# A second attention moved from three bf16 parts to two rounded float32 parts, with heads paired in halves of the array

## Chip, core and metric

One core of one Trainium2 chip runs the whole program. Times are microseconds (us) on the device. The engines are TensorE (PE, and PEld for its weight loads), VectorE (DVE), ScalarE (ACT), GpSimd (POOL) and SyncE (SP, which issues the DMAs). The span is the time from the first to the last instruction of the profiled execution.

## The reference

Four sequences of 2,048 tokens, 256 channels, float32. Two layers: a normalisation with a gated recurrence and a routed attention of 4 heads of 64 channels, then a normalisation with a causal attention and a token-shifted feed-forward part. The change is in the causal attention of the second layer:

```
H, Dh = (16, 16)                      # 16 heads of 16 channels, S = 2048
scores = jnp.einsum('bhid,bhjd->bhij', Qh, Kh) / jnp.sqrt(Dh)
causal = jnp.tril(jnp.ones((S, S)))
scores = scores * causal - NEG_BIG * (1.0 - causal)
attn = jax.nn.softmax(scores, axis=-1)
vals = jnp.einsum('bhij,bhjd->bhid', attn, Vh)
x = x + vals.transpose(0, 2, 1, 3).reshape(B, S, d) @ W_o + b_o + feed_forward(xn)
```

## The kernel before

The program runs in stages, each a block with one instruction stream per engine: `constants`, `recurrence`, `route`, `project`, `attend0` (first attention), `between` (sums of the first layer, projections of the second, its feed-forward part), `attend1` (second attention) and `close`. Stages meet at a barrier; within one, engines are ordered by semaphores.

`between` handles 16 blocks of 512 tokens. It projects q and k into PSUM, and splits each of four 128x512 results (two of q, two of k) into three bf16 parts: ScalarE rounds the first (line 1126), VectorE subtracts it (`left`, line 1202) and rounds the second (line 1205), GpSimd subtracts again (line 1169). Six DMAs per block store the parts. TensorE's next products in the same PSUM banks wait for VectorE's remainder (`rest_h`).

`attend1` has 16 units, each with four heads (`G1`) of one sequence. For a unit SyncE loads six slices of 16 rows for q and six for k, so that one 96-row bf16 matmul gives the six part products of a score; row 96 of q holds minus the row's maximum, row 96 of k holds ones. The next unit's loads are issued at the start of the present one.

Maxima and scores are computed separately. A chunk (line 1409) is a 128-query tile of one head against up to 512 keys, in one of three banks (`chunk_ps`); VectorE takes the maximum over it, by a plain reduction (line 1527) or, on the diagonal, by one that adds the mask `upper` (line 1532). A unit has 160 chunks, and they run 88 chunks (22 groups) ahead of the scores. When a block of 512 queries has its maxima (`peaked`), TensorE turns them (line 1453), VectorE rounds them to bf16 (line 1543), and four DMAs write them into row 96 of q (line 1384).

A group is 128 keys against 512 queries for the four heads; a unit has 40, and on the diagonal they narrow to 384, 256 and 128 queries. For each head TensorE forms a transposed score (line 1438) in one of three banks (`score_ps`), which may be written again only when ScalarE has taken its exponential (line 1483) into a ring of 16. GpSimd clears what lies above the diagonal (line 1511). The products with V (line 1421) of the group before use four column parts of 32, one for each head, in one bank. V has ones beside it, so the same products give the sums. After a block ScalarE copies the bank (`u`, line 1490), TensorE turns it in four matmuls (line 1466) and VectorE divides (lines 1550 and 1553).

The order of TensorE's work in a group is written by hand: score 0, chunk 0, score 1, chunk 1, score 2, chunk 2, score 3, then turns of maxima that are due, the products of the group before, and chunk 3; turns of finished blocks follow. In the printed functions `at(d)` gives the unit `d` steps away, and `before` the score that last used the same bank.

Of the kernel before, what the change touches and what calls it, by code (L numbers as in the profile page):

```python
# [7 lines left out]
ALU = mybir.AluOpType  # L8
# [98 lines left out]
def constants(nc, ident, fold, upper):  # L107


    with ExitStack() as ctx:  # L110
# [5 lines left out]
        def _(e):  # L116
            e.memset(ident, 0.0).then_inc(cleared, 1)
            e.memset(fold, 0.0).then_inc(cleared, 1)
            e.memset(upper, 0.0).then_inc(cleared, 1)
            e.wait_ge(cleared, 3)  # L120
# [5 lines left out]
            e.affine_select(out=upper[:, BLOCK - P:], in_=upper[:, BLOCK - P:], compare_op=ALU.is_ge, fill=LOWEST, base=0,  # L126
                            pattern=[[-1, P]], channel_multiplier=1).then_inc(shaped, 1)
            e.wait_ge(shaped, 3)
            e.affine_select(out=fold, in_=fold, compare_op=ALU.not_equal, fill=1.0, base=-DH0,
                            pattern=[[-1, DH0]], channel_multiplier=1).then_inc(shaped, 1)  # L130
            e.wait_ge(shaped, 4)
# [757 lines left out]
def between(nc, x, o0, yT, W_o0, b_o0, Wq, Wk, Wv, bq, bk, bv, b_o1, W_r, W_k, W_v, mu_r, mu_k, ident, parts1, v1, base, passed):  # L889
# [11 lines left out]
    with ExitStack() as ctx:  # L901
# [20 lines left out]
        parts = sb("parts", [P, 2, 3, 4, BLOCK], BF16)  # L922
        left = sb("left", [P, 4, BLOCK])
# [18 lines left out]
        part_h, rest_h, part_m, part_l = sem("part_h"), sem("rest_h"), sem("part_m"), sem("part_l")  # L942
# [3 lines left out]
        WEIGHTS = 4 + 3 + 2 + 2 + 3  # L946
        block = ctx.enter_context(nc.Block())

        @block.sync
        def _(e):  # L950
# [12 lines left out]
            def body(at):  # L963
# [9 lines left out]
                if cur is not None:  # L973
                    s = cur
                    e.wait_ge(part_m, (s.t + 1) * 4)
                    e.wait_ge(part_l, (s.t + 1) * 4)
                    for a in range(3):
                        for r in range(2):
                            e.dma_start(at_step(parts_v, s.b)[s.q, a, r], parts[:, s.slot, a, 2 * r:2 * r + 2])\
                                .then_inc(parts_out[s.slot], 16)  # L980
# [8 lines left out]
            for slot in range(2):  # L989
                e.wait_ge(parts_out[slot], 16 * 6 * NBLK // 2)  # L990
                e.wait_ge(vs_out[slot], 16 * (H1 // G1) * NBLK // 2)
# [3 lines left out]
        def _(e):  # L995
# [50 lines left out]
            def body(at):  # L1046
# [29 lines left out]
                if cur is not None:  # L1076
# [3 lines left out]
                    e.wait_ge(rest_h, t * 4 + 2)  # L1080
                    e.wait_ge(mixed, (t + 1) * 2 * C)
                    columns(even_ps, turned_w[:, 1], mix[:, s.slot, 1], kf_ready)
                    e.wait_ge(rest_h, t * 4 + 4)
# [18 lines left out]
        def _(e):  # L1102
# [7 lines left out]
            def body(at):  # L1110
# [6 lines left out]
                if cur is not None:  # L1117
                    s, t = cur, cur.t
                    wait(e, parts_out[s.slot], s.turn * 16 * 6)
                    for o in range(4):  # L1120
# [5 lines left out]
                        e.activation(parts[:, s.slot, 0, o], src, ACT.Identity, bias=bias[:, o:o + 1]).then_inc(part_h, 1)  # L1126
# [24 lines left out]
        def _(e):  # L1151
# [4 lines left out]
            def body(at):  # L1156
# [7 lines left out]
                if cur is not None:  # L1164
                    s, t = cur, cur.t
                    wait(e, parts_out[s.slot], s.turn * 16 * 6)
# [21 lines left out]
        def _(e):  # L1188
# [7 lines left out]
            def split(s, o):  # L1196

                t = s.t
                e.wait_ge(part_h, t * 4 + o + 1)
                wait(e, part_l, (t - 1) * 4 + o + 1)  # L1200
                src = (even_ps, odd_ps)[o // 2][:, o % 2]
                e.scalar_tensor_tensor(out=left[:, o], in0=src, scalar=bias[:, o:o + 1], in1=parts[:, s.slot, 0, o],
                                       op0=ALU.add, op1=ALU.subtract).then_inc(rest_h, 1)
                e.wait_ge(rest_h, t * 4 + o + 1)
                e.tensor_copy(parts[:, s.slot, 1, o], left[:, o]).then_inc(part_m, 1)

            def body(at):
                nxt, cur = at(1), at(0)
                if cur is not None:
                    wait(e, parts_out[cur.slot], cur.turn * 16 * 6)  # L1210
# [77 lines left out]
def attend1(nc, parts1, v1, o1, ident, upper, passed):  # L1288
# [8 lines left out]
    R = 6 * DH1  # L1297
    Q_PARTS, K_PARTS = (0, 0, 1, 0, 2, 1), (0, 1, 0, 2, 0, 1)
    HV = 2 * DH1
    RING, BANKS, LEAD = 16, 3, 88  # L1300
    CBANKS = 3
# [4 lines left out]
    CHUNKS = [(q, j, h, kc) for q in range(QB) for j in range(S) for h in range(G1) for kc in range(q + 1)]  # L1306
    assert len(CHUNKS) == N and NG % 2 == 0
    CHUNK_END = [(LAST[q] + 1) * G1 for q in range(QB)]
# [5 lines left out]
    def after_maxima(g, lag):  # L1314

        return [(d, q) for d in (0, 1) for q in range(QB) if (CHUNK_END[q] - LEAD) // G1 - 1 + lag == g - d * NG]

    def chunk_at(x):

        return (0, x + LEAD) if x + LEAD < N else (1, x + LEAD - N)  # L1320

    MASKED = [sum(1 for q, kt in GROUPS[:g + 1] if kt >= S * q) * G1 for g in range(NG)]

    def same_bank_before(x, banks):

        return x - banks if x >= banks else max(y for y in range(N) if y % banks == x) - N

    before, chunk_before = ([same_bank_before(x, banks) for x in range(N)] for banks in (BANKS, CBANKS))

    def turns_before(at, g, after, lag):  # L1330

        t = [at(d).t - d for d in (-1, 0, 1) if at(d) is not None][0]
        ahead = sum(1 for x in range(g) for d, _ in after(x, lag) if d == 1)
        own = sum(1 for x in range(g) for d, _ in after(x, lag) if d == 0)
        behind = sum(1 for x in range(g, NG) for d, _ in after(x, lag) if d == -1)
        early = sum(1 for x in range(NG) for d, _ in after(x, lag) if d == 1)
        number = t * QB - behind + own + early + ahead
        return min(number, units * QB) if isinstance(number, int) else number
# [374 lines left out]
```

## Time and profile before

| | |
|---|---|
| device time, three runs | 4285.76, 4297.69, 4307.26 us (median 4297.69) |
| span of the profiled execution | 4287.0 us, of which that execution's own device time is not given apart; the median of the runs is 10.7 us more than this span |
| TensorE busy | 3941.9 us (92%) |
| VectorE busy | 3158.5 us (74%) |
| ScalarE busy | 2368.2 us (55%) |
| GpSimd busy | 1390.9 us (32%) |
| mean granted clock of TensorE | 0.955 |

Busy time of TensorE counts a matmul to its modelled end, and ends overlap the next start, so the distance between starts tells more than the duration. Line numbers are those of the functions printed above.

### The profile page before, as it was taken

How to read it: one execution, taken by the hardware profiler on the slowest of the kernel's cores; microseconds unless marked ns; L12 is line 12 of the kernel's file. 1: busy time of each engine (PE TensorE's matmuls, PEld its weight loads, DVE VectorE, ACT ScalarE, POOL GpSimd, SP SyncE). 2: the span in 40 equal slices, each digit the busy share in tenths (PEclk: the TensorE clock that was granted, in tenths of full speed). 3: DMA queues.
4: the chain of work that ended last, by engine and by line, in shares of the span. 5: the costliest groups of instructions: out<-in, count | busy, mean ns of one | idle time of the engine just before them, and what ended most of it. 6: DMA issues, size and time to landing. Idle time of an engine off the chain costs nothing. (4 is left out here: it accounts for less than half of the span.)

```text
span 4287.0 us, 81390 instructions
## 1 busy us (share of the span) xinstructions
PE 3941.9 (92%) x20496; PEld 1989.4 (46%) x20496; DVE 3158.5 (74%) x6537; ACT 2368.2 (55%) x4299; POOL 1390.9 (32%) x1837
## 2 busy tenths in 40 slices
PE   7576999999999999979996999999999999999998
PEld 3265555555555555557774233333333333333326
DVE  7655787777777777647775888887878787887851
ACT  7632555555555555523331466666667676676672
POOL 1100556565666656634442111111111111111110
PEclk9887999999999999989997799999999999999999
DMA  4366211122111311045545223323322122223207
GB/s 143 104 225 233 71 41 42 42 66 52 42 42 43 75 42 41 7 140 172 169 160 128 43 45 45 45 46 45 46 37 39 32 42 40 46 46 47 46 6 239
DMA packets 304725, 323.14 MB, mean 75 GB/s; under 512 B 135162, under 2 KB 253050, under 8 KB 296058
## 3 DMA queue, kind: packets, MB, share of 16 engines
q1 hardware_dynamic: 304250, 317.57, 30.3%
q8 instruction: 206, 3.38, 0.4%
q14 instruction: 269, 2.20, 0.2%
HBM read 182.89 MB, written 125.83 MB: 72 GB/s over the span
## 5 line engine op out<-in xcount | busy, mean ns | idle before, releaser
L1483 ACT ACTIVATE attend_probs<-attend_score_ps 128x512 f32<-128x512 f32 (+3 forms) x2560 | 1203.4, 541 | 653.9 <-PE attend_score_ps L1438 645.1
L1527 DVE TENSOR_REDUCE attend_part<-attend_chunk_ps 128x1 f32<-128x512 f32 x1536 | 991.2, 682 | 88.4 <-PE attend_chunk_ps L1409 84.7
L778 ACT ACTIVATE attend_probs<-attend_score_ps,attend_scale_u 128x512 f32<-128x512 f32 x1024 | 700.9, 688 | 539.6 <-PE attend_score_ps L736 497.6
L1409 PE MATMUL attend_chunk_ps<-attend_ks,attend_qs 96*128 96x512 bf16 (+3 forms) x2560 | 915.8, 365 | 76.5 <-DMA attend_v<-v 36.4
L1438 PE MATMUL attend_score_ps<-attend_qs,attend_ks 97*128 97x512 bf16 (+3 forms) x2560 | 892.5, 356 | 46.5 <-issue 22.7
L819 DVE TENSOR_REDUCE attend_part<-attend_chunk_ps 128x1 f32<-128x512 f32 x1024 | 675.1, 683 | 296.5 <-PE attend_chunk_ps L703 296.1
L801 POOL TENSOR_TENSOR attend_sum_p<-attend_sum_p,attend_probs 128x512 f32<-128x512 f32 x576 | 761.5, 1322 | 311.6 <-ACT attend_probs L778 272.5
L1511 POOL TENSOR_SCALAR_AFFINE_SELECT attend_probs<-attend_probs 128x128 f32<-128x128 f32 x1024 | 295.7, 292 | 1591.7 <-ACT attend_probs L1483 1569.7
L1532 DVE CUSTOM_DVE_ANT_0 attend_masked_out<-attend_chunk_ps,program_upper 128x128 f32<-128x128 f32 (+3 forms) x1024 | 490.6, 486 | 233.2 <-PE attend_chunk_ps L1409 217.3
L1409 PEld LDWEIGHTS attend_chunk_ps<-attend_ks,attend_qs 96*128 96x128 bf16 x2560 | 249.9, 98 | 856.5 <-DVE attend_part L1527 409.1
L1421 PE MATMUL attend_pv_ps<-attend_probs,attend_v 128*32 128x512 f32 (+3 forms) x5120 | 610.7, 549 | 0.5 <-POOL attend_probs L1511 0.5
L711 PE MATMUL attend_pv_ps<-attend_probs,attend_v 128*64 128x512 f32 x2048 | 495.9, 605 | 0.0
L736 PE MATMUL attend_score_ps<-attend_qa,attend_ka 96*128 96x512 f32 x1024 | 452.9, 442 | 9.0 <-issue 8.8
L703 PE MATMUL attend_chunk_ps<-attend_ka,attend_qa 96*128 96x512 f32 x1024 | 418.9, 414 | 26.9 <-DMA attend_v<-v 24.5
L736 PE MATMUL attend_score_ps<-attend_qb,attend_kb 97*128 97x512 f32 x1024 | 407.9, 398 | 0.0
L1438 PEld LDWEIGHTS attend_score_ps<-attend_qs,attend_ks 97*128 97x128 bf16 x2560 | 251.1, 99 | 219.0 <-ACT attend_probs L1483 60.2
L736 PEld LDWEIGHTS attend_score_ps<-attend_qa,attend_ka 96*128 96x128 f32 x1024 | 195.7, 191 | 199.9 <-issue 167.0
L703 PEld LDWEIGHTS attend_chunk_ps<-attend_ka,attend_qa 96*128 96x128 f32 x1024 | 198.9, 195 | 100.5 <-DVE attend_part L819 32.0
L801 POOL TENSOR_TENSOR attend_sum_p<-attend_probs 128x512 f32<-128x512 f32 x64 | 81.8, 1277 | 480.5 <-ACT attend_probs L778 302.9
L711 PEld LDWEIGHTS attend_pv_ps<-attend_probs,attend_v 128*64 128x64 f32 x2048 | 124.2, 136 | 232.2 <-issue 175.1
L832 DVE TENSOR_TENSOR attend_sum_v<-attend_sum_v,attend_probs 128x512 f32<-128x512 f32 x192 | 208.8, 1088 | 14.2 <-ACT attend_probs L778 10.0
L736 PEld LDWEIGHTS attend_score_ps<-attend_qb,attend_kb 97*128 97x128 f32 x1024 | 194.9, 190 | 23.1
(200 smaller groups left out, 4101.0 us busy)
## 6 DMA issues: line engine op xcount, KB each, us to landing
parts<-between_parts SPq DMA_DIRECT2D x96, 256.0 KB, 2.5
attend_qs<-parts SPq DMA_DIRECT2D x96, 256.0 KB, 8.2
attend_ks<-parts SPq DMA_DIRECT2D x96, 256.0 KB, 18.1
qk_hi<-project_hi SPq DMA_DIRECT2D x32, 512.0 KB, 4.2
qk_lo<-project_lo SPq DMA_DIRECT2D x32, 512.0 KB, 5.4
o<-attend_out SPq DMA_DIRECT2D x128, 128.0 KB, 2.0
v<-between_vs SPq DMA_DIRECT2D x64, 256.0 KB, 3.6
attend_v<-v SPq DMA_DIRECT2D x16, 1024.0 KB, 23.9
```

What stands on the lines that cost most here:

```text
L703: e.matmul(chunk_ps[:, x % CBANKS], qa[:, s.side, s.q * BLOCK + j * P:s.q * BLOCK + (j + 1) * P], ka[:, s.side, kc * BLOCK:(kc + 1) * BLOC ...
L711: e.matmul(pv_ps[half, :], v[:, s.side, x], probs[:, x % RING], start=(x < 2), stop=(x >= KT - 2))\
L736: mm = e.matmul(score_ps[:, x % BANKS], k_[:, cur.side, x * P:(x + 1) * P], q_[:, cur.side, cur.q * BLOCK:(cur.q + 1) * BLOCK], start=(hal ...
L778: e.activation(probs[:, x % RING], score_ps[:, x % BANKS], ACT.Exp, scale=scale_u[:, s.side:s.side + 1]).then_inc(exp_done, 1)
L801: e.tensor_tensor(sum_p[:], a, probs[:, x % RING], ALU.add).then_inc(added_p, 1)
L819: e.tensor_reduce(part[:, x // QB, x % QB:x % QB + 1], chunk_ps[:, x % CBANKS], AX.X, ALU.max).then_inc(chunk_read, 1)
L1409: e.matmul(chunk_ps[:, n % CBANKS, 0:width], qs[0:R, s.slot, h, tile:tile + P], ks[0:R, s.slot, h, kc * BLOCK:kc * BLOCK + width], start=T ...
L1421: mm = e.matmul(pv_ps[h * HV:(h + 1) * HV, off:], v[:, s.slot, kt, h * HV:(h + 1) * HV], probs[:, (g * G1 + h) % RING, off:], start=(kt == ...
L1438: e.matmul(score_ps[:, x % BANKS, off:], ks[:, cur.slot, h, kt * P:(kt + 1) * P], qs[:, cur.slot, h, q * BLOCK + off:(q + 1) * BLOCK], sta ...
L1483: e.activation(probs[:, x % RING, off:], score_ps[:, x % BANKS, off:], ACT.Exp, scale=DH1 ** -0.5).then_inc(exp_done, 1)
L1527: e.tensor_reduce(part[:, h, j, 1 + kc:2 + kc], src, AX.X, ALU.max).then_inc(chunk_read, 1)
L1532: e.tensor_tensor_reduce(masked_out[:, n % 2, 0:width], src[:, 0:width], upper[:, BLOCK - width:], 1.0, LOWEST, ALU.add, ALU.max, part[:, ...
```

## The change

The parts become two of rounded float32. In `between` ScalarE rounds the first (`hi`), VectorE's one subtraction writes the second (`lo`), and four DMAs of twice the size store them. The cast and GpSimd's subtraction go.

In `attend1` a head needs 3 x 16 = 48 rows and the row of maxima. Heads 0 and 2 lie in rows 0 to 63, heads 1 and 3 in rows 64 to 127 (`w`). The ones are written over rows 32 to 63 and 96 to 127 of k before any load, and SyncE, TensorE and VectorE wait for that. Instead of chunks there are pairs: the same tile for two heads, one matmul for each half, in two banks; two such pairs of banks take turns (`item_ps`). VectorE reduces both banks in one instruction. On the diagonal TensorE adds the mask first, with four bf16 matmuls (`pick`, `later`) of 64 rows and 128 columns. Turns of maxima and of outputs have no bank of their own: they are written beside a narrow diagonal pair and read with it (they ride). The score banks stay three. The order in a group becomes score 0, score 1, pair, score 2, score 3, pair, products. Pairs run 44 (22 groups) ahead.

```diff
 between:
-        parts = sb("parts", [P, 2, 3, 4, BLOCK], BF16)
-        left = sb("left", [P, 4, BLOCK])
+        hi, lo = sb("hi", [P, 2, 4, BLOCK], F32R), sb("lo", [P, 2, 4, BLOCK], F32R)
...
-                    wait(e, parts_out[s.slot], s.turn * 16 * 6)
-                    for o in range(4):
-                        e.wait_ge(part_m, t * 4 + o + 1)
-                        e.tensor_tensor(parts[:, s.slot, 2, o], left[:, o], parts[:, s.slot, 1, o], ALU.subtract).then_inc(part_l, 1)
...
-                e.wait_ge(rest_h, t * 4 + o + 1)
-                e.tensor_copy(parts[:, s.slot, 1, o], left[:, o]).then_inc(part_m, 1)
 attend1:
-    R = 6 * DH1
+    W, U = 2, G1 // 2
+    HALF = P // W
+    R = 3 * DH1
+    Q_PARTS, K_PARTS = (0, 1, 0), (0, 0, 1)
-    RING, BANKS, LEAD = 16, 3, 88
-    CBANKS = 3
+    RING, BANKS, LEAD = 16, 3, 44
+    PAIRS = [(q, j, u, kc) for q in range(QB) for j in range(S) for u in range(U) for kc in range(q + 1)]
+    PEAK_RIDE = [narrow(PAIR_END[q] + 3, MINUS_AT) for q in range(QB)]
...
+            def pair(s, t, n, rides):
+                bank = item_ps[:, side(t, n)]
+                for kind, q, r in rides:
+                    e.wait_ge(peaked if kind == "peak" else u_ready, r.t * QB + q + 1)
+                wait(e, item_read, number(t, n) - 1)
...
+                    for w in range(W):
+                        rows = slice(w * HALF, w * HALF + R)
+                        mm = e.matmul(bank[:, w, 0:width], qs[rows, s.slot, u_, tile:tile + P],
+                                      ks[rows, s.slot, u_, kc * BLOCK:kc * BLOCK + width], start=True, stop=(kc < q))
+                    for a in range(2 if kc == q else 0):
+                        for w in range(W):
+                            rows = slice(w * HALF, (w + 1) * HALF)
+                            mm = e.matmul(bank[:, w, j * P:(j + 1) * P], pick[rows, a], later[rows, a], start=False, stop=(a == 1))
+                for kind, q, r in rides:
+                    if kind == "peak":
+                        for w in range(W):
+                            rows = slice(w * HALF, (w + 1) * HALF)
+                            mm = e.transpose(bank[:, w, MINUS_AT:MINUS_AT + HALF], peak[rows], ident[rows, rows])
+                    if kind == "turn":
+                        for j in range(S):
+                            for w in range(W):
+                                rows = slice(w * HALF, (w + 1) * HALF)
+                                mm = e.transpose(bank[:, w, TURN_AT + j * HALF:TURN_AT + (j + 1) * HALF],
+                                                 u[rows, q % 2, j * P:(j + 1) * P], ident[rows, rows])
+                mm.then_inc(item_ready, 1)
...
+                wait(e, exp_done, s.t * N + before[x] + 1)
+                rows = slice(h % W * HALF, h % W * HALF + R + 1)
+                e.matmul(score_ps[:, x % BANKS, off:], ks[rows, s.slot, h // W, kt * P:(kt + 1) * P],
+                         qs[rows, s.slot, h // W, q * BLOCK + off:(q + 1) * BLOCK], start=True, stop=True)\
+                    .then_inc(scores_ready, 1)
...
+                    for half in range(2):
+                        if cur is not None:
+                            for w in range(W):
+                                score(cur, g, half * W + w)
+                        if half in work:
+                            pair(*work[half])
...
-            e.memset(ks[R:R + 1], 1.0).then_inc(consts, 1)
+            for w in range(W):
+                e.memset(ks[w * HALF + HALF // 2:(w + 1) * HALF].bitcast(F32), 1.0).then_inc(consts, 1)
...
+                    last = e.tensor_reduce(part[:, u_ * W:(u_ + 1) * W, j, kc], bank[:, :, 0:width], AX.X, ALU.max)
```

## Rows read from the trace of the kernel before

**Rows 1.** Head of the profile's page: span and instructions.
```profile
span 4287.0 us, 81390 instructions
```

**Rows 2.** Busy time by stretch; columns: stretch, length, each engine (matmuls), granted clock, DMA.
```profile
2349.40:2394.00 44.60, 41.34 (x90) 9.15 (x91) 43.69 (x134) 0.00 (x0) 0.00 (x0) 0.50 0.28 35
2394.00:4195.00 1801.00, 1711.06 (x10468) 569.57 (x10466) 1424.04 (x3705) 1228.13 (x2624) 295.69 (x1024) 0.97 0.26 41
```

**Rows 3.** The same columns: two single units, and the chunks ahead of them.
```profile
3512.00:3620.90 108.90, 105.65 (x664) 36.18 (x663) 91.65 (x241) 76.54 (x165) 18.56 (x64) 1.00 0.28 45
3398.40:3512.00 113.60, 106.62 (x645) 36.17 (x644) 89.93 (x236) 75.18 (x162) 18.57 (x64) 0.95 0.29 44
...
2360.00:2375.00 15.00, 14.12 (x28) 2.73 (x27) 14.76 (x43) 0.00 (x0) 0.00 (x0) 0.50 0.00 1
```

**Rows 4.** Group by shape: count, busy us, mean ns of one, idle before and its releaser.
```profile
L1483 ACT ACTIVATE attend_probs<-attend_score_ps 128x512 f32<-128x512 f32 x1792 | 935.1, 607 | 461.2 <-PE attend_score_ps L1438 460.7
```

**Rows 5.** Groups by shape of VectorE and TensorE, the same columns.
```profile
L1527 DVE TENSOR_REDUCE attend_part<-attend_chunk_ps 128x1 f32<-128x512 f32 x1536 | 991.2, 682 | 88.4 <-PE attend_chunk_ps L1409 84.7 <-DVE attend_peak L1564 1.8
L1532 DVE CUSTOM_DVE_ANT_0 attend_masked_out<-attend_chunk_ps,program_upper 128x512 f32<-128x512 f32 x256 | 173.5, 687 | 62.3 <-PE attend_chunk_ps L1409 61.2 <-DVE attend_part L1527 0.8
L1532 DVE CUSTOM_DVE_ANT_0 attend_masked_out<-attend_chunk_ps,program_upper 128x128 f32<-128x128 f32 x256 | 72.7, 285 | 58.0 <-PE attend_chunk_ps L1409 52.9 <-DVE attend_part L1532 3.5 <-DVE attend_part L1527 0.5
...
L1421 PE MATMUL attend_pv_ps<-attend_probs,attend_v 128*32 128x512 f32 x3584 | 485.5, 614 | 0.0
```

**Rows 6.** Timeline of a wide group: start us, us, engine, line.
```profile
3001.01 0.38 PE L1438 MATMUL attend_score_ps<-attend_qs,attend_ks 97*128 97x512 bf16 x1
3001.25 1.89 DVE L1527 TENSOR_REDUCE attend_part<-attend_chunk_ps 128x1 f32<-128x512 f32 x3
3001.32 1.06 PE L1421 MATMUL attend_pv_ps<-attend_probs,attend_v 128*32 128x512 f32 x8
...
3002.32 0.39 PE L1409 MATMUL attend_chunk_ps<-attend_ks,attend_qs 96*128 96x512 bf16 x1
...
3002.54 0.38 PE L1438 MATMUL attend_score_ps<-attend_qs,attend_ks 97*128 97x512 bf16 x1
...
3002.96 1.57 ACT L1483 ACTIVATE attend_probs<-attend_score_ps 128x512 f32<-128x512 f32 x3 [0.78 <-PE attend_score_ps L1438]
```

**Rows 7.** Timeline, first attention, float32 matmuls after products with V.
```profile
1211.43 0.50 PE L736 MATMUL attend_score_ps<-attend_qa,attend_ka 96*128 96x512 f32 x1
...
1211.77 0.40 PE L736 MATMUL attend_score_ps<-attend_qb,attend_kb 97*128 97x512 f32 x1
...
1212.00 0.40 PE L703 MATMUL attend_chunk_ps<-attend_ka,attend_qa 96*128 96x512 f32 x1
```

**Rows 8.** Timeline: TensorE's next score waits for an exponential.
```profile
3203.26 2.09 ACT L1483 ACTIVATE attend_probs<-attend_score_ps 128x512 f32<-128x512 f32 x4
...
3203.93 0.10 PEld L1438 LDWEIGHTS attend_score_ps<-attend_qs,attend_ks 97*128 97x128 bf16 x1 [0.24 <-ACT attend_probs L1483]
```

**Rows 9.** Timeline of TensorE: late row, low clock, a turn; durations of line 703.
```profile
2536.20 0.39 PE L1438 MATMUL attend_score_ps<-attend_qs,attend_ks 97*128 97x512 bf16 x1 [1.65 <-DMA attend_qs<-attend_row]
...
2400.24 1.93 PE L1421 MATMUL attend_pv_ps<-attend_probs,attend_v 128*32 128x512 f32 x8
2402.11 0.61 PE L1409 MATMUL attend_chunk_ps<-attend_ks,attend_qs 96*128 96x512 bf16 x1
...
2966.98 0.65 PE L1466 MATMUL attend_turn_ps<-program_ident,attend_u 128*128 128x128 f32 x4
...
L703 PEld LDWEIGHTS attend_chunk_ps<-attend_ka,attend_qa x1024: 186/190/338, 411.8 to 1780.0; 96*128 96x128 f32 x171
```

**Rows 10.** Timeline of the start of attend1.
```profile
2318.84 2.69 SPq L1372 DMA_DIRECT2D attend_qs<-parts  x6
...
2322.31 13.71 DVE L1518 MEMSET attend_ks<- 1x16384 bf16 x1 [6.77 <-issue]
```

**Rows 11.** Timeline in between: the remainder that TensorE waits for.
```profile
2220.98 0.39 PE L1010 MATMUL between_odd_ps<-between_w_hi,between_xs_hi 128*128 128x256 f32 x1 [1.23 <-DVE between_left L1202]
```

More of the change, by code:

```diff
@@ new lines, in attend1, with narrow @@
+    MINUS_AT, TURN_AT = 3 * P, 2 * P
+    def narrow(first, columns):
+        return min(n for n in range(first, 3 * NP) if PAIRS[n % NP][3] == PAIRS[n % NP][0]
+                   and (PAIRS[n % NP][1] + 1) * P <= columns)
+    PEAK_RIDE = [narrow(PAIR_END[q] + 3, MINUS_AT) for q in range(QB)]
+    TURN_RIDE = []
+    for q in range(QB):
+        first = 2 * (LAST[q] + 3) + LEAD
+        while narrow(first, TURN_AT) % NP in [n % NP for n in PEAK_RIDE]:
+            first += 1
+        TURN_RIDE.append(narrow(first, TURN_AT))
@@ new lines, in attend1, with number, side @@
+    RIDES = {n: [("peak", q, PEAK_RIDE[q] // NP) for q in range(QB) if PEAK_RIDE[q] % NP == n]
+             + [("turn", q, TURN_RIDE[q] // NP) for q in range(QB) if TURN_RIDE[q] % NP == n] for n in range(NP)}
+    AFTER_LAST = [n for n in range(NP) if any(back == 1 for _, _, back in RIDES[n])]
+    def number(t, n):
+        if isinstance(t, int) and t + n // NP == units:
+            return units * NP + AFTER_LAST.index(n % NP)
+        return t * NP + n
+    def side(t, n):
+        return (AFTER_LAST.index(n) if isinstance(t, int) and t == units else n) % 2
@@ L1310, in after_block, with pairs_at @@
+    def pairs_at(at, g):
+        for x in (2 * g + LEAD, 2 * g + 1 + LEAD):
+            d, n = x // NP, x % NP
+            s, before = at(d), at(d - 1)
+            if s is None and before is None:
+                continue
+            t = s.t if s is not None else before.t + 1
+            rides = [(kind, q, at(d - back)) for kind, q, back in RIDES[n] if at(d - back) is not None]
+            if s is not None or rides:
+                yield s, t, n, rides
     def after_block(g, lag):
         return [(d, q) for d in (-1, 0) for q in range(QB) if LAST[q] + lag == g - d * NG]
-    def after_maxima(g, lag):
-        return [(d, q) for d in (0, 1) for q in range(QB) if (CHUNK_END[q] - LEAD) // G1 - 1 + lag == g - d * NG]
@@ L1458, in body @@
[L1458 to L1467 removed]
+                    work = {n % 2: (s, t, n, rides) for s, t, n, rides in pairs_at(at, g)}
@@ L1565, in body @@
+                    for s, t, n, rides in pairs_at(at, g):
+                        read(s, t, n, rides)
+                        if s is not None and n + 1 in PAIR_END:
+                            q = PAIR_END.index(n + 1)
+                            e.wait_ge(item_read, number(t, n) + 1)
+                            e.tensor_reduce(peak[:, 0:G1 * S], part[:, :, :, 0:1 + q].rearrange("p h s n -> p (h s) n"), AX.X, ALU.max,
                                             negate=True).then_inc(peaked, 1)
```

279 lines of the change are left out of this document (114 added, 165 removed).

## The prediction

> **What bounds the kernel now.** I read the page's head for the span [rows 1], then the stretches of the stages for busy time and granted clock [rows 2]. The change touches `constants` (the first 3 us), the splitting in `between`, and all of `attend1`, which holds 1,801 of 4,287 us: 112.6 us for each of its 16 units. Single units come next [rows 3]: one at clock 1.00 takes 108.9 us, one whose clock averaged 0.95 takes 113.6. So 108.9 us is the undisturbed unit, and the rest is lost to stalls and low clock. TensorE is busy 105.65 of 108.9 us, VectorE 91.65, ScalarE 76.54. An exponential of 512 columns takes ScalarE 0.607 us, and it sits idle 461 us ahead of these, waiting for scores [rows 4]. The costs of other instructions are in [rows 5], and one wide group (four heads, 512 columns) in order of time is in [rows 6].
>
> A wide group there: after the products with V begin at 3001.32, the next chunk starts 1.00 us later; then chunks and scores follow about 0.22 us apart (3002.32, 3002.54), seven steps in all, and the last score is followed by the products 0.31 us later (3001.01 to 3001.32). 7 x 0.22 + 0.31 + 1.00 = 2.85 us, less where chunks are narrow; 40 groups in 108.9 us are 2.72 each. VectorE needs four reductions per group at 0.60 us ((1.89 - 0.68) / 2, the pace of three in a row in [rows 6]), 2.4 us and its small work, and this sets the pace where the scores are narrow. So TensorE's column count bounds the wide groups and VectorE the narrow ones, both near 2.7 us.
>
> **VectorE's part of the change.** 160 reads of one bank become 80 reads of two. The masked form shows what columns cost: 687 ns at 512, 285 ns at 128 [rows 5], so 0.402 us for 384 and 0.53 for 512, which leaves 0.07 of the 0.60 as fixed. A full pair is 2 x 0.53 + 0.07 = 1.13 us instead of two at 0.60. The masked form goes: 64 per unit, 0.285 to 0.687 us each [rows 5] and 0.08 for fetching the result; in its place a plain read of both banks over the same columns, 0.34 to 1.13 us a pair. Per unit 48 x 1.13 + 32 x 0.74 = 78 us of reads instead of about 90. VectorE leaves the bound in wide groups; two full pairs set 2.27 us in some narrow ones. Outputs now come in two multiplications instead of one, some 0.3 us four times a unit; the 0.6 us per wide group that VectorE then has free (2.87 below, less 2.27) hides them, and if VectorE were the bound they would cost 1.2 us a unit.
>
> **TensorE's part.** Scores and maxima become rounded float32 on 49 and 48 rows, two heads in two halves of the array. Whether halves run beside each other no row shows; the nearest is the products with V, four column parts of 32: eight matmuls of 614 ns each [rows 5] are done in 1.06 us [rows 6], so such parts do overlap. I take overlap for the halves: a pair costs one step. The step is 0.23 us, that of float32 matmuls in the first attention (1211.77 to 1212.00, [rows 7]). TensorE's own work per wide group is then 4 x 0.23 + 0.1 + 1.3 = 2.3 us instead of 2.85. In the Trainium skill, "TensorE: Matmul & The Clock Gate", Part 3, row-tiled matmuls start a few ns apart and four of 32 rows measured 3.07 times faster; by it a pair is one step, as taken; no row here has row tiles. The same section lets a weight load overlap a running matmul only if the row group differs; here the trace disagrees, since the stream of [rows 7] keeps its 0.23 us step with full-height loads of 0.19 us between same-row matmuls. By the rule, each step of a half would be 0.42 us.
>
> **The wait that takes the bound.** There are still three score banks, so the score of head 3 may not begin before the exponential of head 0 of the same group is done, and head 0 comes only after the products with V. Before, chunks filled that time; now little is left to fill it. Step by step for a wide group: exponential's end to the weight load of head 3, 0.07 us ([rows 8]: 3203.26 + 0.60, then 3203.93); float32 weights not yet loaded, 0.11 (0.50 instead of 0.40 for the first matmul after the products, [rows 7]); the odd pair behind it, 0.23; to the products, 0.31; the products and the change back, 1.00; the score of head 0 with its weights, 0.50; to ScalarE, 0.04 (3002.54 + 0.38 to 2.96, [rows 6]); the exponential, 0.61 [rows 4]. Sum 2.87 us, 0.15 above today's mean. The same chain today, without the two weight terms, is 2.63 and lies under 2.85. Each 128 columns less take off 0.37 (products 0.21, score 0.05, exponential 0.11).
>
> A unit has 28 wide groups: 80.4 us. Its 12 narrow ones are four at 2.50, two at 2.12 and two at 1.75 by the chain, three at 2.27 and one at 2.00 by two pair reads: 26.6. To this come: the mask, four 64-row matmuls of 128 columns behind each of 32 diagonal pairs; 24 of these are odd pairs, with the products queued behind them, about 0.08 each beyond the drain of the shorter last matmul, 2.0; eight are even and hidden under the exponential wait. Transposes now ride in pairs: a turn is eight of half height, four steps if halves overlap, as today's four in 0.65 us ([rows 9], 2966.98); two of the four turns ride odd pairs and are exposed, two are under the wait; four peak rides on odd pairs at 0.15; together 1.9. The copy of u, as long as an exponential, now falls into ScalarE's chain and delays head 0's exponential by some 0.4, 4 x 0.4 = 1.6. Unit: 80.4 + 26.6 + 5.5 = 112.5 against 108.9, 16 x 3.6 = +58 us. Bounds: without both weight terms (64-row loads might be shorter) and with the extras hidden, 28 x 2.65 + 25 + 2 = 101; with every extra doubled, 118.
>
> **The other edits.** In `between` two casts per half and GpSimd's third part go. TensorE waits 1.23 us in a block for the remainder that stands behind a cast [rows 11]; without casts VectorE is there in time: 16 x 1.23 = -20 us (bounds 0 and that). Stores are 4 x 512 KB instead of 6 x 256 KB per block, and nobody waits for them until two blocks later. At the start of `attend1` the ones are now set on 2 x 32 rows of 8,192 float32, and the loads must wait for this. Today's clearing has 16,384 elements in 13.71 us [rows 10]; two of 8,192 take the same 13.7, from 2322.3 to 2336.0, and loads issued at 2318.8 today start then: +17. The 44 leading pairs (26 at the full 1,024 columns, 18 narrower) are read in about 40 us instead of 44.6 [rows 2]: -4. Seven more selects in `constants`, each waiting for the last, +3. Together -4. The loads of a unit keep their bytes and 16-row targets, so they keep their time, and the row transfer that is late behind them (1.65 us, [rows 9]) stays late: it rides pair 51, at group 3 instead of 4, still behind the unit's loads in SyncE's queue and needed at group 12.
>
> **The clock.** A few matmuls after that 1.65 us gap the clock falls to the lower of its two levels, 1.2 instead of 2.4 GHz (0.61 us for a chunk of 0.39, at 2402.11 in [rows 9]). With TensorE at 2.3 of 2.87 us its stream is thinner than now. I add one more such stretch in every second unit, at the 4.7 us by which the two units of [rows 3] differ: 8 x 4.7 = +38.
>
> **Sum.** 4287 + 58 - 4 + 38 = 4379 us of span. The three device times (median 4297.7) lie 10.7 above the span on the median: 4390 us.
>
> **Rivals.**
> *The clock stays low.* At the low level the clock did not come back in 2360 to 2375, although TensorE was busy 14.12 of 15 us with evenly spaced matmuls [rows 3]; it came back near 2404, when the products made the stream dense. It is low when `attend1` starts [rows 2]. At that level, from [rows 9] (products to next chunk 1.87, float32 weights 0.34, a 512-column matmul 0.61 and somewhat more in full), the chain is 0.07 + 0.20 + 0.43 + 0.57 + 1.87 + 0.83 + 0.04 + 0.61 = 4.6 us, with gaps in it, where today's low stretches are dense and end soon. A unit is then about 175 us (28 x 4.6, the narrow ones 0.65 less for each 128 columns, extras 7): 4840 if half the time is spent so, 5300 if all. The skill's same page, Part 1, says that idle gaps between bursts hold the clock at half rate; the row of 2360 to 2375 agrees. 0.22.
> *The halves do not overlap* (the change doesn't do what it says). Then 8 x 0.23 + 0.31 + 1.00 = 3.1 us per wide group, masks at 0.4 for 32 pairs and transposes undivided: about 130 us a unit, 4294 + 21 x 16 = 4630. Against it: the column parts overlap. 0.10.
> *Faster.* The place is the chain after the products: if a 64-row float32 weight load does not delay (2.65 us instead of 2.87) and masks hide, the unit is 101 to 103, and the time 4298 - 4 - 7 x 16 = 4185. It turns faster once the unit is under 108. For it: VectorE's 12 us per unit are truly freed, and narrow groups gain 0.5 us each. 0.26.
>
> **How the numbers follow.** Chain-bound and slightly slower has 0.42, with its own range 4290 to 4470. No change means within 0.5%, 21 us, about what can be told here: 0.12 (0.10 from the forecast case, 0.02 from the faster one). Faster 0.24; slower 0.32 + 0.22 + 0.10 = 0.64. Range 4190 to 4900: below it lies part of the faster case (0.07), above it the larger half of the low clock (0.12).
>
> **What would show it.** Right: starts of two matmuls of a pair under 20 ns apart; pair reads near 1.13 us apart; wide groups near 2.9 us with ScalarE idle some 0.5 us in each, waiting for the score of head 0, and head 3's weight load released by ScalarE; first pair near 2346 (2349.4 + 17 - 20). Wrong: wide groups under 2.7 us, or a granted clock of 0.5 over long stretches of `attend1`, or matmuls of a pair 0.2 us apart.

## The result, and the profile after

The changed kernel takes 4445.97 us (median of four, 4414.45 to 4460.60) where the kernel before, beside it on the same chip, takes 4293.23: a ratio of 1.034, 95% interval 1.030 to 1.039, slower. 4390 was forecast. The profiled execution took 4414.45 us, its span is 4412.7 for 4287.0 before [rows 1]. Executions more than 1.5% above the fastest of the same kernel count as slow and no comparison below rests on them; there are four, three of run 11 and one of run 10.

The head of the page after, and the stretches of the stage; columns as in [rows 2]:

```profile
span 4412.7 us, 79481 instructions
```
```profile
2346.00:2393.00 47.00, 33.31 (x180) 17.07 (x182) 40.97 (x47) 0.00 (x0) 0.00 (x0) 0.50 0.24 30
2393.00:4324.00 1931.00, 1789.50 (x12750) 776.51 (x12746) 1355.36 (x1554) 1199.98 (x2624) 290.37 (x1024) 0.86 0.25 38
```

The second row answers to the 1801 us of [rows 2], 130 us longer. VectorE has 69 us less to do, ScalarE 28 less, so neither became the bound. What stands out is the granted clock: 0.86 for 0.97. It has two levels, 1.0 (2.4 GHz) and 0.5 (1.2 GHz), so (1 - 0.86) x 2, over a quarter of the stage, was spent at the lower one.

One wide group at full clock, the changed kernel's answer to [rows 6]:

```profile
2473.54 2.06 ACT L1508 ACTIVATE attend_probs<-attend_score_ps 128x512 f32<-128x512 f32 x4 [0.95 <-PE attend_score_ps L1461]
...
2474.98 1.07 PE L1474 MATMUL attend_pv_ps<-attend_probs,attend_v 128*32 128x512 f32 x8
2475.98 0.19 PEld L1461 LDWEIGHTS attend_score_ps<-attend_qs,attend_ks 49*128 49x128 f32 x2 [0.84 <-ACT attend_probs L1508]
2475.98 0.50 PE L1461 MATMUL attend_score_ps<-attend_qs,attend_ks 49*128 49x512 f32 x2
...
2476.32 0.40 PE L1433 MATMUL attend_item_ps<-attend_ks,attend_qs 48*128 48x512 f32 x2
...
2476.56 0.40 PE L1461 MATMUL attend_score_ps<-attend_qs,attend_ks 49*128 49x512 f32 x1
2476.57 2.06 ACT L1508 ACTIVATE attend_probs<-attend_score_ps 128x512 f32<-128x512 f32 x4 [0.97 <-PE attend_score_ps L1461]
2476.76 2.46 DVE L1559 TENSOR_REDUCE attend_part<-attend_item_ps 128x2 f32<-128x1024 f32 x2 [0.23 <-PE attend_item_ps L1433]
2477.22 0.18 PEld L1461 LDWEIGHTS attend_score_ps<-attend_qs,attend_ks 49*128 49x128 f32 x1 [0.71 <-ACT attend_probs L1508]
2477.22 0.49 PE L1461 MATMUL attend_score_ps<-attend_qs,attend_ks 49*128 49x512 f32 x1 [0.27 <-ACT attend_probs L1508]
...
2477.23 0.73 PE L1433 MATMUL attend_item_ps<-attend_ks,attend_qs 48*128 48x512 f32 x2
...
2477.89 1.06 PE L1474 MATMUL attend_pv_ps<-attend_probs,attend_v 128*32 128x512 f32 x8
```

Read it as a circle: products 2474.98, head 0's score 2475.98 (1.00), its exponential 2476.57 (0.59), head 3's weight load released by ScalarE 2477.22 (0.65), odd pair and products 2477.89 (0.67): 2.91 us, piece by piece close to the forecast chain. ScalarE idles 0.95 and 0.97 in front of the two fours shown, where some 0.5 was forecast: four exponentials in a row take 2.06, and not 4 x 0.61.

Now the start of the longest low stretch (TensorE's timeline), and the busy times over it:

```profile
3239.95 0.93 PE L1461 MATMUL attend_score_ps<-attend_qs,attend_ks 49*128 49x512 f32 x2 [3.14 <-issue]
3240.54 0.77 PE L1433 MATMUL attend_item_ps<-attend_ks,attend_qs 48*128 48x512 f32 x2
```
```profile
3239.70:3304.60 64.90, 64.65 (x315) 28.79 (x315) 37.25 (x40) 31.04 (x68) 9.18 (x32) 0.50 0.48 71
```

Behind a gap of 3.14 us the clock is at 0.50 and stays there for 64.9 us. Between the first products and the last, the granted clock is low for 517 us in 29 stretches; before, 92 us in 13, none over 10.2.

The falls also begin differently. Of the 12 that begin inside the stage before, 11 stand within 3 us of an idle time of TensorE of 1 us or more. In the changed kernel 28 begin inside the stage (the one left over, in each kernel, lasts from before the first products): 12 stand behind such an idle time, as before, and 16 do not; in the 8 us ahead of those 16 TensorE never idles more than 0.51 us. One of them, the stretch at full clock and the one that follows it:

```profile
2567.20:2584.30 17.10, 15.69 (x147) 7.58 (x144) 12.00 (x16) 11.12 (x27) 4.53 (x16) 1.00 0.05 10
2584.30:2615.00 30.70, 30.70 (x139) 11.71 (x139) 15.38 (x18) 13.85 (x27) 0.00 (x0) 0.50 0.02 5
```

The idle times of 1 us and more are the same in both kernels, 12 with 35.5 us before and 12 with 35.9 us after. So the added low clock does not come from more or longer stalls.

To part the clock from the work I took the 40 groups of a unit, from products to products, used only groups that lay wholly at full clock, and summed the medians of the 40 positions. I call this the clean unit. It is 106.8 us, against 108.6 before: **at full clock the changed kernel is the faster one**. From first to last products (639 groups, 15.98 units) the stage takes 1920.4 us, 215 above its clean units; before it took 1792.5, 57 above them.

### The profile page after: what moved, and what is told of

It is laid out like the page before. It is cut to its first block and busy times, and to the rows that moved or that the text cites. A ratio compares the mean times of both kernels' runs of the same rounds, so it can differ in the third digit from the quotient of the medians.

```text
span 4412.7 us, 79481 instructions
## 1 busy us (share of the span) xinstructions
PE 4006.8 (91%) x22864; PEld 2203.6 (50%) x22864; DVE 3042.7 (69%) x4235; ACT 2340.8 (53%) x4299; POOL 1314.4 (30%) x1781
## 5 line engine op out<-in xcount | busy, mean ns | idle before, releaser
L1559 DVE TENSOR_REDUCE attend_part<-attend_item_ps 128x2 f32<-128x1024 f32 (+3 forms) x1280 | 1332.3, 1064 | 533.3 <-PE attend_item_ps L1433 342.5
L1508 ACT ACTIVATE attend_probs<-attend_score_ps 128x512 f32<-128x512 f32 (+3 forms) x2560 | 1173.3, 540 | 820.1 <-PE attend_score_ps L1461 815.4
L1461 PE MATMUL attend_score_ps<-attend_qs,attend_ks 49*128 49x512 f32 (+3 forms) x2560 | 901.0, 491 | 138.1 <-ACT attend_probs L1508 92.3
L825 DVE TENSOR_REDUCE attend_part<-attend_chunk_ps 128x1 f32<-128x512 f32 x1024 | 674.4, 683 | 296.2 <-PE attend_chunk_ps L709 295.9
L1461 PEld LDWEIGHTS attend_score_ps<-attend_qs,attend_ks 49*128 49x128 f32 x2560 | 397.9, 206 | 944.7 <-ACT attend_probs L1508 705.5
L1433 PE MATMUL attend_item_ps<-attend_ks,attend_qs 48*128 48x512 f32 (+3 forms) x2560 | 680.8, 439 | 67.9 <-DMA attend_v<-v 54.5
L1474 PE MATMUL attend_pv_ps<-attend_probs,attend_v 128*32 128x512 f32 (+3 forms) x5120 | 691.5, 617 | 0.0
L709 PE MATMUL attend_chunk_ps<-attend_ka,attend_qa 96*128 96x512 f32 x1024 | 419.5, 415 | 26.6 <-DMA attend_v<-v 23.9
L1433 PEld LDWEIGHTS attend_item_ps<-attend_ks,attend_qs 48*128 48x128 f32 x2560 | 300.3, 213 | 85.4 <-issue 56.5
L1439 PE MATMUL attend_item_ps<-program_later,program_pick 64*128 64x128 bf16 x2048 | 209.8, 242 | 0.0
```

The source lines that it names most:

```text
L709: e.matmul(chunk_ps[:, x % CBANKS], qa[:, s.side, s.q * BLOCK + j * P:s.q * BLOCK + (j + 1) * P], ka[:, s.side, kc * BLOCK:(kc + 1) * BLOC ...
L825: e.tensor_reduce(part[:, x // QB, x % QB:x % QB + 1], chunk_ps[:, x % CBANKS], AX.X, ALU.max).then_inc(chunk_read, 1)
L1433: mm = e.matmul(bank[:, w, 0:width], qs[rows, s.slot, u_, tile:tile + P], ks[rows, s.slot, u_, kc * BLOCK:kc * BLOCK + width], start=True, ...
L1461: e.matmul(score_ps[:, x % BANKS, off:], ks[rows, s.slot, h // W, kt * P:(kt + 1) * P], qs[rows, s.slot, h // W, q * BLOCK + off:(q + 1) * ...
L1474: mm = e.matmul(pv_ps[h * HV:(h + 1) * HV, off:], v[:, s.slot, kt, h * HV:(h + 1) * HV], probs[:, (g * G1 + h) % RING, off:], start=(kt == ...
L1508: e.activation(probs[:, x % RING, off:], score_ps[:, x % BANKS, off:], ACT.Exp, scale=DH1 ** -0.5).then_inc(exp_done, 1)
```

## The experiments

T1 and "theory 1" stand for the chain through head 0's exponential, T2 and "theory 2" for a thin stream that leaves the clock low. All times are medians beside the kernel before on the same chip (4286.10 us for runs 1 to 4, 4290.39 for 5 to 8, 4291.52 for 9 to 11). Where a run is set against the changed kernel, which did not run beside it, that is taken at 1.034 times these: 4432 us for the first four, 4437 for the others, each uncertain by some 20 us (the interval of 1.030 to 1.039). "Low" is the time at clock 0.5 between the first and the last products of the profiled execution, "clean" the clean unit.

| kernel | time, us | to before (95%) | clean, us | low, us |
|---|---|---|---|---|
| before | | 1 | 108.6 | 92 |
| changed | 4446.0 | 1.034 (1.030 to 1.039) | 106.8 | 517 |
| 1 pairs first | 4236.7 | 0.990 (0.987 to 0.993) | 99.1 | 274 |
| 2 even pair twice | 4354.1 | 1.018 (1.015 to 1.021) | 107.4 | 231 |
| 3 loads later | 4342.8 | 1.016 (1.012 to 1.021) | 106.9 | 296 |
| 4 half exponential | 4300.8, one | | 100.8 | 397 |
| 5 = 1 and 3 | 4162.9 | 0.970 (0.968 to 0.972) | 99.1 | 171 |
| 6 = 1, 2 and 3 | 4204.0 | 0.980 (0.978 to 0.982) | 102.2 | 124 |
| 7 before, loads later | 4247.7 | 0.991 (0.989 to 0.993) | 108.5 | 48 |
| 8 no mask | 4512.8, one | | 104.0 | 880 |
| 9 = 5, V and Q early | 4140.0 | 0.966 (0.965 to 0.967) | 99.0 | 177 |
| 10 no mask, pair twice | 4301.8, nine | 1.003 (1.001 to 1.004) | 105.3 | 231 |
| 11 = 8, four times | 4462.0, the fastest | 1.040 | 104.0 | 1095, in the longest |

**1, the odd pair out of the chain.**

```diff
-                        if half in work:
-                            pair(*work[half])
+                        for n in ((0, 1) if half == 0 else ()):
+                            if n in work:
+                                pair(*work[n])
```

> Both pairs of a group are issued ahead of the scores of heads 2 and 3 instead of the odd one behind them. Theory 1 (head 3's score waits for head 0's exponential, and everything up to head 0 of the next group stands behind it): the odd pair's 0.23 us leaves the chain, so a wide group at full clock takes 2.64 us instead of 2.87, and a unit about 101 instead of 107. Theory 2 (the low granted clock costs the rest): its share of attend1, 529 us of 1932 in the changed kernel, should shrink somewhat, since the stream has shorter gaps; the time then is 4414 - 95 to 4414 - 200, 4210 to 4320 us. Rival (TensorE's own work or VectorE's reads set the pace): no change, 4400 to 4450 us.

Wide groups took 2.61 us at full clock instead of 2.85, the clean unit 99.1 (about 101 was expected), the kernel 4236.7 us. Its timeline of a wide group:

```profile
2460.84 0.18 PEld L1461 LDWEIGHTS attend_score_ps<-attend_qs,attend_ks 49*128 49x128 f32 x1 [0.23 <-ACT attend_probs L1509]
...
2461.27 1.06 PE L1474 MATMUL attend_pv_ps<-attend_probs,attend_v 128*32 128x512 f32 x8
2462.27 0.18 PEld L1461 LDWEIGHTS attend_score_ps<-attend_qs,attend_ks 49*128 49x128 f32 x2 [0.84 <-ACT attend_probs L1509]
...
2462.61 0.57 PE L1433 MATMUL attend_item_ps<-attend_ks,attend_qs 48*128 48x512 f32 x4
```

From head 3's weight load to the products it is now 0.43 us (2460.84 to 2461.27) for 0.67: the odd pair's step is what left. The same work in another order is 0.2 us a group faster, so TensorE's amount of work was not the bound. T1 holds. The clean units give 7.7 x 16 = 123 us; the rest of the 195 (4432 to 4236.7) came with less low clock.

**2, more work under the wait.** The edit repeats the even pair's two matmuls with the same operands.

```diff
-                    for w in range(W):
+                    times = 2 if n % 2 == 0 else 1
+                    for last, w in [(a == times - 1, w) for a in range(times) for w in range(W)]:
```

> The matmuls of the even pair of each group are issued twice, with the same result: 0.23 us more work for TensorE per group, under the wait of head 3's score for head 0's exponential. Theory 1 alone: nothing changes at full clock (2.87 us a wide group). Theory 2 (the clock stays low because TensorE's stream is thin): the stream is denser, the low stretches in attend1 shrink from 529 us to under 350, and the time falls by 30 us or more in spite of more work, to under 4390. Rival (TensorE's amount of work sets the pace): 640 groups x 0.2 = +130 us, 4540.

The clean unit hardly moved (107.4), low clock fell from 517 to 231 us, and the time fell by 78 us in spite of 1,231 more matmuls. Only T2 makes that of extra work. What the added work took away is the second kind of fall: 19 of the 20 that begin inside the stage stand behind an idle time of 1 us or more, and one does not, for 16 in the changed kernel.

**3, fewer falls.**

```diff
-                if at(1) is not None:
-                    load(at(1))
                 for g in range(NG):
+                    if g == 4 and at(1) is not None:
+                        load(at(1))
```

> The loads of the next unit are issued at group 4 instead of group 0, behind the row transfer for block 2, which then need not stand behind 4 MB of loads; nothing else moves. Theory 2 (a gap lets the clock fall, and the thin stream does not bring it back for 17 to 65 us): the wait for the row in each unit goes, fewer low stretches begin, 529 us of low clock fall to under 350, and the time drops by 16 x 3 for the waits and 40 for the clock, to 4320 to 4360. Rival (low stretches begin at the 5 us stalls of the loop and of themselves, the row is late for another reason): under 20 us gained. The loads could also come late for the first pairs of the next unit at group 18; then it is slower.

TensorE's waits for scores, first in the changed kernel, then in this one (line, releaser: us in total, times, longest):

```profile
PE attend_score_ps L1461 <- ACT attend_probs L1508: 92.3, 356, 0.6
PE attend_score_ps L1461 <- DMA attend_qs<-attend_row: 19.0, 7, 3.6
PE attend_score_ps L1461 <- issue: 16.9, 5, 3.9
```
```profile
PE attend_score_ps L1461 <- ACT attend_probs L1508: 104.4, 389, 0.9
PE attend_score_ps L1461 <- issue: 17.1, 6, 3.7
```

The wait for the row is gone. It was 19 us in itself (26 with that of the weight loads), but some 90 us of time went with it. The gap's price is the low clock behind it: low clock fell by 221 us, from 517 to 296. The falls without such a gap stay as many as they were, 16.

**4, a shorter exponential.** It leaves work out: of a full score only half the columns are taken.

```diff
-                            e.activation(probs[:, x % RING, off:], score_ps[:, x % BANKS, off:], ACT.Exp,
+                            few = off if off else BLOCK // 2
+                            e.activation(probs[:, x % RING, few:], score_ps[:, x % BANKS, few:], ACT.Exp,
```

> Leaves work out: the exponential of a full score is taken of its last 256 columns only, the rest of the probabilities are set once at the start of attend1 (about 7 us). ScalarE then needs about 0.39 instead of 0.61 us for each. Theory 1: the exponential of head 0 is a term of the chain, so a wide group at full clock falls from 2.87 to about 2.65 us. Rival (TensorE's or VectorE's work sets the pace): it stays at 2.87.

Wide groups: 2.65 us. One of ScalarE's four exponentials is in the chain, and it gave back its own 0.2 us and no more, though all four shrank.

**8 and 11, less work.** The edit drops the four mask matmuls of each diagonal pair.

```diff
-                    for a in range(2 if kc == q else 0):
+                    for a in range(0):
```

> The changed kernel without the mask matmuls of the diagonal pairs (leaves that work out; the maxima are then taken over masked columns too). The prediction put 2.0 us a unit on them: 24 odd pairs at 0.08. If so, the sum of the medians of the groups of a unit at full clock falls by about 2 us, in the odd pairs' groups alone. If the masks set the length of the narrow groups or give the gaps that hold the clock low: by over 5 us a unit.

> The same kernel without masks once more, timed. Theory 2: 4450 to 4530 us, slower than the changed kernel by 1% or more although it leaves work out. If the first run was an accident of one execution: 4414 or less.

At full clock the masks cost 106.8 - 104.0 = 2.8 us a unit, 45 us in all, so 4392 us was due for 4437. The five executions took 4512.8 us (run 8) and 4462.0, 4540.0, 4576.8 and 4582.4 us (run 11), at mean granted clocks of 0.870, 0.884, 0.860, 0.850 and 0.847: even the shortest is 70 us above what was due, and the time grows as the clock falls. That this kernel is slower than the changed one is less sure: 4462 is 0.6% above 4437, about the changed kernel's own spread. I had not expected this of run 8. Its first unit, busy times and timeline:

```profile
2395.80:2557.90 162.10, 161.65 (x675) 62.47 (x673) 88.09 (x98) 76.72 (x165) 18.36 (x65) 0.50 0.11 19
```
```profile
2499.10 1.94 PE L1474 MATMUL attend_pv_ps<-attend_probs,attend_v 128*32 128x512 f32 x8
2500.97 0.79 PE L1461 MATMUL attend_score_ps<-attend_qs,attend_ks 49*128 49x512 f32 x2
...
2503.66 1.94 PE L1474 MATMUL attend_pv_ps<-attend_probs,attend_v 128*32 128x512 f32 x8
```

The whole unit runs at 0.50, with 4.56 us from products to products; the clock, low since before the stage, is first seen high 283 us after its first products. TensorE shows as busy for nearly all of it: a busy row at 0.50 is no sign that the clock is about to come back.

**10, the work put back elsewhere.**

> The changed kernel without its mask matmuls (leaves that work out, the maxima take masked columns in), but with the even pair's matmuls issued twice. Theory 2 (a thin stream keeps the clock low): without the masks one run took 4512.8 us with 1003 us of low clock from the leading pairs on, although it has less to do; with as much work added elsewhere, the low stretches shrink to under 450 us and the time falls to 4330 to 4380. Rival (the masks matter by their place or by what they wait for): it stays above 4450.

4301.8 us, 160 below the shortest execution of runs 8 and 11, and low clock 231 us instead of 880 or 1095. (One of its ten executions took 11,779 us, for a reason that is not known; with it the median is 4302.6.) So it is not what the masks do or where they stand; other matmuls in the stream do as well, and better than I expected. Of the 20 falls inside the stage one stands without an idle time of 1 us ahead of it, for 7 of 20 in run 8.

**5, 6 and 7, together and on the kernel before.**

> Both pairs ahead of the scores of heads 2 and 3, and the next unit's loads behind the row transfer. Theory 1 and 2: the first edit alone gave wide groups of 2.61 us and 4236.7 us, but its group 10 still takes 6.68 us in the median unit for 2.24 in the undisturbed one, since the faster groups reach the row for block 2 earlier; with the loads later that goes, 16 x 4.4 = -70 us, and fewer low stretches: 4140 to 4180 us, a unit near 101.5. Rival (the row is late by its own length, whatever the loads do): 4230 us.

> As the kernel with both edits, and the even pair's matmuls issued twice. If the clock alone decides, the low stretches that are left shrink and it is 10 to 30 us faster than without the repetition. If TensorE's work is now near the pace (4 x 0.23 + 2 x 0.23 + 1.3 = 2.7 us and 0.23 more, against 2.61 measured with overlaps), it is slower, by up to 640 x 0.2 = 130 us.

> The kernel before, with the next unit's loads issued at group 5 instead of 0, behind its row transfer for block 2. Tells how much of that gain has nothing to do with the change. Theory 2: its waits for the row are short (1.65 us, and no more than one a unit) and its dense stream brings the clock back within 3 to 10 us, so it gains 16 x 1.65 = 26 us plus some 16 x 2 for the clock: 4230 to 4260. Rival (the effect is as large there): 4210 or less.

Run 5 came out in the range expected for its time, with the row's wait gone. Busy times of runs 5, 6 and 7 from first to last products, one kernel each:

```profile
2398.40:4064.60 1666.20, 1589.35 (x12704) 685.22 (x12704) 1315.20 (x1547) 1210.16 (x2616) 288.62 (x1016) 0.95 0.30 45
```
```profile
2407.70:4105.10 1697.40, 1634.60 (x13937) 772.38 (x13939) 1317.54 (x1547) 1226.95 (x2616) 290.40 (x1016) 0.96 0.29 44
```
```profile
2396.60:4150.60 1754.00, 1685.07 (x10436) 562.30 (x10435) 1415.76 (x3696) 1220.60 (x2616) 295.06 (x1016) 0.99 0.27 42
```

In run 6 the repetition still raises the clock, but its work no longer fits under the wait: the clean unit grows by 3.1 us, 50 us in all, and the better clock returns only part. Run 7 shows that the later loads also help the kernel before, by 43 us, not 90: its low clock fell by 44 us (92 to 48), that of the changed kernel by 221. Against run 7, run 5 is 85 us faster, which is what two parts and pairs are worth when the order suits them.

**9, the best version.** K's loads alone wait for the ones; V and Q go ahead.

```diff
+                e.dma_start(v[:, s.slot], at_step(v1, s.t)).then_inc(unit_in[s.slot], 16)
                 for r, (tile, order) in enumerate(((qs, Q_PARTS), (ks, K_PARTS))):
+                    if r == 1:
+                        e.wait_ge(consts, 3)
...
-                e.dma_start(v[:, s.slot], at_step(v1, s.t)).then_inc(unit_in[s.slot], 16)
...
-            e.wait_ge(consts, 3)
```

> The kernel with both edits (pairs first, loads later: 4162.9 us), and at the start of attend1 only the K loads wait for VectorE to set its rows to one; V and Q are loaded meanwhile. The prediction charged +17 us for loads behind that memset. They take 31 us in the changed kernel (2315.4 to 2346.5), 4 MB of which two thirds could run ahead in the 15.6 us of the memset: the first pair comes 10 to 15 us earlier, 4148 to 4153 us. Rival (the later stages of between take as much from the DMA engines, or the leading pairs are not on the path): no change, 4163.

Start of the stage in the changed kernel, then in this one:

```profile
2315.44 2.68 SPq L1391 DMA_DIRECT2D attend_qs<-parts  x6
```
```profile
2294.90 3.02 SPq L1394 DMA_DIRECT2D attend_qs<-parts  x6
...
2311.90 0.17 DVE L1550 MEMSET attend_peak<- 128x128 f32 x1
2312.09 2.64 SPq L1394 DMA_DIRECT2D attend_ks<-parts  x6
```

The first products come 19 us earlier than in run 5 (2379.2 for 2398.4) and the kernel is 23 us faster: 4140.0 us, 3.4% below the kernel before. V and Q had the 17 us until the memset was done (2294.90 to 2312.09); I had allowed 10 to 15 us.

## Why the prediction was right, and where it was not

The sign, the place of the new bound and the range were right, and 4390 stands 56 us under the median. That it is so near is in part luck, as the steps show, and one of the prediction's own signs of being wrong was met: the clock stands at 0.50 over long stretches of `attend1`, 64.9 us in the longest. 34 of the 56 are the span (4379 forecast, 4412.7 measured); the others are the spread of executions, whose median lies 33 us above the profiled span, where I had added 10.7. Step by step:

**The chain** of 2.87 us for a wide group: measured 2.85 at the median of clean ones. Runs 1 and 4 took one term out each and the group shrank by that term (0.24 and 0.21 us). VectorE's work fell as forecast. Its pair reads, from the groups by shape and from a timeline:

```profile
L1559 DVE TENSOR_REDUCE attend_part<-attend_item_ps 128x2 f32<-128x1024 f32 x872 | 1050.1, 1224 | 387.3 <-PE attend_item_ps L1433 339.4 <-PE attend_item_ps L1439 40.3
```
```profile
3066.75 2.36 DVE L1559 TENSOR_REDUCE attend_part<-attend_item_ps 128x2 f32<-128x1024 f32 x2 [0.79 <-PE attend_item_ps L1439]
```

One takes 1.22 us, two in a row 2.36, so they follow each other 1.14 us apart (1.13 forecast), and VectorE waits for TensorE, not the reverse.

**The halves overlap**, though not always as forecast. The last row below is one line's summary over the instant of one pair, durations as min, median, max:

```profile
3066.17 0.40 PE L1433 MATMUL attend_item_ps<-attend_ks,attend_qs 48*128 48x512 f32 x2
```
```profile
L1433 PE MATMUL attend_item_ps<-attend_ks,attend_qs x2: 397/397/397, 3066.2 to 3066.2; 48*128 48x512 f32 x2
```

Two matmuls of 397 ns fill 0.40 us together; they begin 4 ns apart. In the Trainium skill, "TensorE: Matmul & The Clock Gate", Part 3, row tiles start a few ns apart: the trace agrees for this pair.

The forecast named starts under 20 ns apart as a sign of being right and 0.2 us apart as one of being wrong. At full clock about six in ten of the pairs of 512 columns are under 20 ns apart. In the wide group shown at the start the odd pair is not: its two matmuls fill 0.73 us, since the first half starts beside head 3's score (2477.22 and 2477.23), which lies in the other half, and the second follows that score. So each half keeps its own order and runs beside whatever the other does; the number of steps is still the forecast's. The steps of one half follow each other 0.24 us apart (2476.32 to 2476.56), as taken, and not 0.42.

**The unit** was put at 112.5 us; clean, it is 106.8. The wide groups are nearly as worked out (28 x 2.85 = 79.8 for 80.4); for the rest 27.0 is left where I had 26.6 + 5.5. Run 8 says more. Without masks the unit is 104.0, where 80.4 + 26.6 + 3.5 = 110.5 would be due, so 6.5 us too much was put beside the masks. The rides and the copy of u were 3.5 in all: even if they cost nothing, the groups themselves, the narrow ones above all, are 3.0 us shorter than worked out. The failed term is therefore the extras and the narrow groups together; the runs don't part them further. The masks were put at 2.0 and cost 2.8. +58 us was forecast and the clean units changed by 16 x (106.8 - 108.6) = -30 (from unrounded units).

**between and the start.** The last products of q, k and v end 21 us earlier (2284.85 for 2305.84; the wait of [rows 11], taken 16 times, was put at 20); the loads leave at 2315.4 behind the memset, the first pair starts at 2346.5 (2346 forecast), the first products at 2398.2 for 2400.2. Forecast -4, measured -2. The memset's charge was real, as run 9 shows.

**The clock is the step that failed in size.** I gave +38 us for one more low stretch of the old length in every second unit. The stretches did not only come more often (29 for 13), they lasted: 17.8 us on average for 7.1. The step took for granted that a fall needs a gap like the late row's 1.65 us, and that the thinner stream would come back as fast as the old one: neither held. 16 of the 28 falls came without such a gap, and the 12 behind one lasted 29.6 us on average where the 11 before lasted 7.8. What lies above the clean units grew by 215 - 57 = 158 us, with no more stalls than before (35.9 and 35.5 us). At 4.55 us for a group of 2.85, 517 us of low clock lose some 190 us by estimate, which is most of the 215. So +58 became -30 and +38 became +158, and the errors of 88 and 120 us cancelled but for 32. That is luck: the forecast was nearer than its steps, and its slowdown was put in the work at full clock, which in fact became faster, while the measured one is all clock. The rival "the clock stays low" had the mechanism and the price: a group at 4.6 us (measured 4.55 in the groups wholly low, 4.56 in the rows of run 8), given to a quarter of the stage instead of half. It was written as a case of its own, when the likeliest outcome was a mixture of both.

The Trainium skill, "TensorE: Matmul & The Clock Gate", Part 1, tells of a kernel in which TensorE idles briefly and often between groups of matmuls, so that its clock goes back and forth between the two levels. The runs agree in direction: removing a gap (run 3), shortening the one in each group (run 1) and filling it (runs 2 and 10) all cut the low time, and with the masks left out (runs 8 and 11) it was 880 and 1095 us. Inside a low stretch the trace shows next to no idle time (64.65 of 64.9 us busy), and the row of 2360 to 2375 that the prediction read as agreeing (14.12 of 15 us busy) is of that kind, so it says little about idle gaps.

**What stays open.** Which property of the stream brings the clock back was not isolated: runs 2, 8 and 10 changed the number of matmuls and the gaps between them together. Nor did a run vary the height of the matmuls, 48 and 49 rows here where the kernel before had 96 and 97, so the smaller share of the array in use stands as an untested rival to the gaps. The falls at the loop's own stalls (16.9 us of issue above) are in every kernel and were not touched.

## What to carry to other kernels

When an edit takes work from TensorE and leaves a wait in its place, cost the kernel twice, once at each clock level, and ask how long a low stretch will last in the new stream, not how long it lasted in the old. With few PSUM banks, write down which instruction waits for a bank and move everything that is free of that wait ahead of it; here one pair moved by two places was worth 195 us. Small transfers that a score waits for go ahead of bulk loads in a queue.

## What the runs showed of the hardware

- Leaving matmuls out need not save time, and repeating some can: without 2,048 mask matmuls the kernel took 4462 us or more where 4392 was due, and repeating matmuls made it 1.8% faster (4354.1 for 4432), or 160 us with the masks out (4301.8 for 4462).
- Waits of 26 us in all cost some 90 us of time (run 3, 4342.8 for 4432).
- The clock falls without a stall too: 16 of 28 falls of the changed kernel have no idle time of TensorE above 0.51 us in the 8 us before them.
- The float32 weight loads of the even pair (rows 0 to 47 and 64 to 111) start at 2476.09 while two matmuls of 0.50 us on the same rows, begun at 2475.98, still run:

```profile
2476.09 0.19 PEld L1433 LDWEIGHTS attend_item_ps<-attend_ks,attend_qs 48*128 48x128 f32 x2
```
